# Expert tiles begun before the last records are scattered, and expert weights split during attention

## The chip, the cores and the metric

The kernel runs on one core of a Trainium2 chip, as one program with an instruction stream for each engine: TensorE (PE), VectorE (DVE), ScalarE (ACT), GpSimd (POOL) and SyncE (SP). The engines meet through semaphores. The metric is the time of one execution on the device in microseconds (us).

## What is computed

One layer of a transformer, in float32: causal attention with 16 heads of 64, then a mixture of 8 experts of which each token takes its best two. Input x is 8 sequences of 512 tokens of 128 numbers. Both halves stand behind a layer norm whose scale and shift come from a modulation vector per sequence, and both results go through a gate per sequence (ga, gb).

```python
h = _layernorm(x) * (1 + ca) + sa
x = x + ga * attention(h, W_K, W_Q, W_V, W_O)
h = _layernorm(x) * (1 + cb) + sb
x = x + gb * ffn(h, ...)

def ffn(xf, rw1, rb1, rw2, rb2, W1, b1, W2, b2):     # 4096 tokens, 8 experts
    score = relu(xf @ rw1 + rb1) @ rw2 + rb2
    gate = softmax(score where among the token's two best, else -inf)
    for e in range(8):
        y = relu(xf @ W1[e] + b1[e]) @ W2[e] + b2[e]  # 128 -> 512 -> 128
        out = out + gate[:, e:e + 1] * y
```

## The kernel before

Products in float32 are made of three products of halves: an operand a is split into a_hi (rounded) and a_lo = a - a_hi, and a_hi*b_hi + a_hi*b_lo + a_lo*b_hi is summed. So each operand needs a copy (hi) and a subtraction (lo) on some engine, and names come in pairs (h_hi, h_lo; r_hi, r_lo; pt_hi, pt_lo).

**Prepare** (0 to some 45 us) normalises x and splits the attention weights.

**Attention** (some 60 to 798 us) runs 32 turns, four per sequence, each with four blocks (s, u). A block makes scores, a softmax and the product with the values. POOL normalises the probabilities (L596) and once per turn adds the output of the turn before into `acc` (L602). SP loads weights per turn, writes doubled keys (`double_keys`: `k_twice`, `k_pad`), and fills the table `slots` in DRAM with empty records, one stretch per turn.

**mix_experts** has three stages. *Routing* goes round by round through the sequences (s = 2 to 10, a few sequences in flight): DVE adds the attention's result to x and takes the moments, POOL makes the power function of the norm (`ln_rstd` L169), DVE makes `ln_rows` (L177) and splits, PE turns and makes the router's hidden layer and scores, DVE copies the scores (`copy_scores` L1158), picks the two best experts of a group of sequences (`pick`, groups in `PICKS`), counts tokens per expert and finds each token's place (`find_slots`). Meanwhile SP loads the expert weights and POOL, ACT and DVE split them (`split_w2` on POOL; W1 into `hT`, which is free by then). A *record* is a token's 128 normalised numbers, its gate and its row number. POOL writes records into `slots` in DRAM, sorted by expert, by 64 indirect DMAs of 128 records (`scatter` L1026, two per 128 tokens): four of them before the last `ln_rstd`, the rest behind it.

*Tiles*: `slots` is then worked off in `EXPERT_TILES` = 39 tiles of 256 records, so many that any split over the experts fits. A table (`tile_tables`, DVE) says each tile's expert and first slot. SP loads, per tile i, the weights (`w1` from `hT`, L992), the biases (L997) and the records (L998). Ahead of tile 0's records SP waits for all 64 scatters; ahead of tile i's it waits, with `IN` = 6, until the answers of tile i-6 have landed:

```python
if i == 0:
    sp.wait_ge(scattered, CHOICES * TILES * 16)
if i >= IN:
    sp.wait_ge(answered[(i - IN) % OUT], ((i - IN) // OUT + 1) * HALVES * 16)
```

PE turns a tile (a pair of transposes, L1400), multiplies by W1; ACT makes the relu (L1146); POOL casts r_hi in two halves (L1069); DVE makes r_lo (L1307); PE multiplies by W2 two tiles later; DVE scales by the gate and adds the bias. POOL writes the answers to the DRAM table `answers` by two indirect DMAs per tile (L1078), each tile's behind a wait until those of the tile before have landed:

```python
if m:
    pool.wait_ge(answered[(m - 1) % OUT], ((m - 1) // OUT + 1) * HALVES * 16)
```

Empty records carry a row number behind the 8192 used rows, so their answers land in spare rows.

*The end*: SP loads the two answers of each token (16 transfers of 256 KB, L1006), POOL adds them (L1082), DVE multiplies by the gate (L1314) and adds x (L1318), SP stores (L1009) in runs of 512 bytes. The gate rows `gate_b` come from a matrix product at the end of routing.

Each engine works in the order in which its instructions are written; nothing reorders them.

## Time and profile before

| what | us |
|---|---|
| median of 3 runs | 1149.45 (1146.28 to 1152.22) |
| the profiled execution | 1146.4 |
| its span, first to last instruction | 1144.6 |

| engine | busy us | share of the span |
|---|---|---|
| PE | 991.9 | 87% |
| DVE | 909.7 | 79% |
| ACT | 790.0 | 69% |
| POOL | 554.0 | 48% |

Times in the rows below are microseconds from the start of the profiled execution. A row of the timeline gives the start, the length, the engine, the line, the operation, what it writes and reads, how many stand together, and in brackets how long the engine had been idle and what released it. "SPq" is SP issuing a transfer. The granted clock of TensorE is a share of its full speed. An engine's share over the whole span is a mean over stages with different limits, so it is read stage by stage.

### The profile page before, as it was taken

To read this page: it belongs to the slowest core of one execution; us is meant where nothing else is said; L and a number is where in the kernel's file an instruction comes from. 1 tells how busy PE (TensorE), PEld (TensorE's weight loads), DVE (VectorE), ACT (ScalarE), POOL (GpSimd) and SP (SyncE) were. 2 spreads that over 40 slices of the span, in tenths; PEclk is the share of its full clock that TensorE was granted. 3 is DMA by queue.
4 is the path that set the end of the run, shared out by engine and by line. 5 is a ranking of instruction groups with operands and counts; after the bars stand their busy time and mean duration, and the time that the engine had idled before them with its cause. 6 is when DMAs were issued, how large, how long until landed. Compare 5 with 4: busy or idle time off the path is not lost. (4 is left out here: it accounts for less than half of the span.)

```text
span 1144.6 us, 26379 instructions
## 1 busy us (share of the span) xinstructions
PE 991.9 (87%) x6585; PEld 890.6 (78%) x6585; DVE 909.7 (79%) x2554; ACT 790.0 (69%) x2018; POOL 554.0 (48%) x845
## 2 busy tenths in 40 slices
PE   4499999999999999999999999998977208999960
PEld 4389999999999999999999999997433108988860
DVE  6789898989898989898989898988875306777755
ACT  2488888888888888888888888886744005555530
POOL 4234444444444444444444444444537765777764
PEclk9799999999999999999999999999988659999985
DMA  7244353435353444353444344431412216656626
GB/s 171 83 131 124 114 140 98 122 116 137 101 138 101 135 122 119 101 154 104 119 119 130 109 119 119 126 87 34 124 28 63 70 64 208 213 206 209 208 91 225
DMA packets 102316, 142.58 MB, mean 125 GB/s; under 512 B 17944, under 2 KB 56736, under 8 KB 102272
## 3 DMA queue, kind: packets, MB, share of 16 engines
q1 hardware_dynamic: 94464, 130.59, 39.5%
q0 software_dynamic: 4544, 9.38, 2.4%
q10 hardware_dynamic: 3264, 2.10, 0.7%
q8 instruction: 18, 0.29, 0.1%
q14 instruction: 26, 0.21, 0.1%
HBM read 18.99 MB, written 28.64 MB: 42 GB/s over the span
## 5 line engine op out<-in xcount | busy, mean ns | idle before, releaser
L596 POOL TENSOR_SCALAR probs<-probs,inv_sum 128x512 f32<-128x512 f32 (+3 forms) x512 | 266.2, 533 | 427.3 <-DVE inv_sum L707 427.3
L664 ACT ACTIVATE probs<-probs,neg_max 128x512 f32<-128x512 f32 (+3 forms) x512 | 285.2, 567 | 4.8 <-DVE neg_max L722 3.2
L703 DVE TENSOR_TENSOR pt_lo<-ps_probsT,pt_hi 128x896 fp32r<-128x896 f32 (+1 forms) x256 | 207.9, 823 | 63.1 <-ACT pt_hi L643 59.6
L722 DVE CUSTOM_DVE_ANT_0 probs<-ps_scores,mask 128x512 f32<-128x512 f32 (+3 forms) x512 | 238.3, 484 | 12.0 <-PE ps_scores L796 5.7
L643 ACT ACTIVATE pt_hi<-ps_probsT 128x896 fp32r<-128x896 f32 (+1 forms) x256 | 166.7, 703 | 104.6 <-PE ps_probsT L818 104.5
L89 PE MATMUL ps_out<-pt_hi,v_hi 128*128 128x256 f32 (+2 forms) x512 | 166.6, 325 | 2.3 <-DVE pt_lo L703 2.2
L90 PE MATMUL ps_out<-pt_lo,v_hi 128*128 128x256 f32 (+2 forms) x512 | 165.8, 324 | 0.0
L91 PE MATMUL ps_out<-pt_hi,v_lo 128*128 128x256 f32 (+2 forms) x512 | 165.8, 324 | 0.0
L795 PE MATMUL ps_scores<-k_twice,q_both 128*128 128x256 f32 (+2 forms) x512 | 162.8, 329 | 1.8 <-DMA k_pad<-k_lo 1.2
L818 PE MATMUL ps_probsT<-ident,probs 128*128 128x128 f32 x1280 | 160.8, 272 | 0.5 <-POOL probs L596 0.5
L796 PE MATMUL ps_scores<-k_pad,q_both 128*128 128x256 f32 (+2 forms) x512 | 160.5, 324 | 0.0
L818 PEld LDWEIGHTS ps_probsT<-ident,probs 128*128 128x128 f32 x1280 | 143.9, 140 | 2.0 <-POOL probs L596 0.7
L795 PEld LDWEIGHTS ps_scores<-k_twice,q_both 128*128 128x128 f32 x512 | 97.0, 189 | 10.8 <-issue 1.4
L89 PEld LDWEIGHTS ps_out<-pt_hi,v_hi 128*128 128x128 f32 x512 | 96.4, 188 | 9.3 <-DVE pt_lo L703 3.4
L664 ACT ACTIVATION_READ_ACCUMULATOR probs<-probs,neg_max 128x1 f32 x512 | 103.6, 202 | 0.0
L796 PEld LDWEIGHTS ps_scores<-k_pad,q_both 128*128 128x128 f32 x512 | 96.6, 189 | 8.8
L91 PEld LDWEIGHTS ps_out<-pt_hi,v_lo 128*128 128x128 f32 x512 | 96.5, 188 | 5.9
L90 PEld LDWEIGHTS ps_out<-pt_lo,v_hi 128*128 128x128 f32 x512 | 96.2, 188 | 5.6
L1307 DVE TENSOR_TENSOR r_lo<-tile_relu,r_hi 128x512 fp32r<-128x512 f32 x78 | 64.3, 860 | 41.7 <-POOL r_hi L1069 41.7
L1078 POOL DMA_INDIRECT answers<-answer,tile_in x78 | 78.3, 1004 | 39.3 <-DMA answers<-answer,tile_in 27.2
L693 DVE TENSOR_TENSOR q_both<-ps_proj,q_both 64x512 fp32r<-64x512 f32 x128 | 88.2, 689 | 4.6 <-ACT q_both L630 0.6
L1133 ACT ACTIVATE h_hi<-ps_turn 128x256 fp32r<-128x256 f32 x39 | 15.0, 385 | 104.3 <-PE ps_turn L1400 104.3
(195 smaller groups left out, 2301.5 us busy)
## 6 DMA issues: line engine op xcount, KB each, us to landing
k_twice<-k_hi SPq DMA_DIRECT2D x256, 128.0 KB, 2.3
w_in<-hT SPq DMA_DIRECT2D x39, 512.0 KB
slots<-empty_records SPq DMA_DIRECT2D x32, 520.0 KB, 3.1
w_in<-aw SPq DMA_DIRECT2D x64, 256.0 KB, 2.3
k_pad<-k_lo SPq DMA_DIRECT2D x128, 128.0 KB, 2.4
tile_in<-slots SPq DMA_DIRECT2D x39, 130.0 KB, 2.3
h_in<-hT SPq DMA_DIRECT2D x8, 512.0 KB, 3.0
w_raw<-in_L_ffn_W SPq DMA_DIRECT2D x16, 256.0 KB, 2.9
```

Source lines behind the costliest of these rows:

```text
L89: nc.tensor.matmul(out, lhs_hi, rhs_hi, start=start, stop=False)
L90: nc.tensor.matmul(out, lhs_hi, rhs_lo, start=False, stop=False)
L91: return nc.tensor.matmul(out, lhs_lo, rhs_hi, start=False, stop=stop)
L596: nc.gpsimd.tensor_scalar(probs[u][:, at], probs[u][:, at], inv_sum[:, u, k:k + 1], 1.0, ALU.mult, ALU.mult).then_inc(normed, 1)
L643: nc.scalar.activation(pt_hi[:, a:b], ps_pt[:, a:b], ACT.Copy).then_inc(pt_hi_done, 1)
L664: nc.scalar.activation(probs[u][:, s_cols(qt)], probs[u][:, s_cols(qt)], ACT.Exp, bias=neg_max[:, u, k:k + 1], scale=-1.0, accum_out=row_s ...
L693: nc.vector.tensor_tensor(q_both[s][rows_of(1 - h), h, :], proj(1)[rows_of(h), :], f32(q_both[s][rows_of(h), h, :]), ALU.subtract).then_in ...
L703: nc.vector.tensor_tensor(pt_lo[:, a:b], ps_pt[:, a:b], f32(pt_hi[:, a:b]), ALU.subtract).then_inc(pt_lo_done, 1)
L722: nc.vector.tensor_tensor_reduce(probs[u][:, s_cols(qt)], ps_s[k % 2][:, 0:WIDTH[qt]], mask[:, S - WIDTH[qt]:S], -SM_SCALE, HUGE, ALU.add, ...
L795: nc.tensor.matmul(ps_s[k % 2][:, 0:cols], q_both[s][:, u, at], k_twice[s][:, u, 0:cols], start=True, stop=False)
L796: nc.tensor.matmul(ps_s[k % 2][:, 0:cols], q_both[s][:, u, at], k_pad[s][:, u, 0:cols], start=False, stop=True).then_inc(scored, 1)
L818: done = nc.tensor.transpose(ps_pt[:, at:at + P], probs[u][:, S_OFF[qt] + j * P:S_OFF[qt] + (j + 1) * P], ident[:])
```

## The change

1. **Early tiles.** The first `FULL_TILES` = 13 tiles are whole tiles of the first `EARLY` = 5 sequences: with 5120 records over 8 experts at least 13 tiles of 256 are full whatever the split. A first table (`whole_tiles`) gives them; SP waits for the 40 scatters of these sequences ahead of tile 0 and for the other 24 ahead of tile 13. The second table (`other_tiles`) and the slots of the last sequence are made by DVE inside the tile loop (i = 2 and 3). POOL issues the 24 late scatters among the answers. `PICKS` is regrouped so that a group ends at sequence 5.
2. **Expert weights** are loaded and split in 32 pieces during attention, one per turn (64 KB of W1 and of W2): SP loads (`load_piece`) and stores to DRAM (`store_piece`), POOL copies and subtracts (`split_piece`). In mix_experts w2 is loaded by one DMA, w1 per tile from DRAM. Tables of biases and gates are written to DRAM at the start of attention, so the bias columns, the gate's matrix product and all splits leave the routing.
3. **DVE's order in routing**: `copy_scores` and `find_slots` stand ahead of `ln_rows`.
4. **r_hi**: ACT makes the first half always, and the second half for the first 13 tiles; POOL keeps the second half of the other 26. r_hi and r_lo lie in `hT`, and w1 has four buffers (`W1S`).
5. **Answers** carry a bounds check that drops those of empty records, and no longer wait for the answers before.
6. **The end**: records get tokens in another order (128 in a row per tile), SP copies x to DRAM behind tile 2's load and loads it back behind tile 19's, laid out by tokens, and the output is stored in runs of 2 KB.
7. One PSUM buffer for the turned tile instead of two.

```diff
-PICKS = [(0, 2), (2, 4), (4, 6), (6, 7), (7, 8)]
+PICKS = [(0, 2), (2, 4), (4, 5), (5, 7), (7, 8)]
+EARLY = 5
+FULL_TILES = (CHOICES * EARLY * S - E * (TILE - 1) + TILE - 1) // TILE
...
+                weights=nc.dram_tensor("split_weights", (2, TURNS, P, 2 * P), F32, kind="Internal").ap(),
+                bias_rows=nc.dram_tensor("bias_rows", (E, P, BIASES), F32, kind="Internal").ap(),
+                gate_rows=nc.dram_tensor("gate_rows", (B, D), F32, kind="Internal").ap(),
+                rows=nc.dram_tensor("rows", (TOKENS, D), F32, kind="Internal").ap())
...
+            def load_piece(i):
+                wait(sp, piece_lo, i)
+                for kind, name in enumerate(("W1", "W2")):
+                    at = dram[name].rearrange("e a b -> (e a b)").rearrange("(n p c) -> n p c", p=P, c=P)
+                    sp.dma_start(piece[:, kind, :], at[bass.ds(i, 1)].rearrange("n p c -> p (n c)")).then_inc(piece_loaded, 16)
+            def store_piece(i):
+                sp.wait_ge(piece_lo, i + 1)
+                sp.dma_start(dram["weights"][:, bass.ds(i, 1), :, :].rearrange("k n p c -> p (k n) c"),
+                             f32(piece_split[:].rearrange("p k v c -> p k (v c)"))).then_inc(piece_stored, 16)
...
+            load_piece(0)
+            with nc.allow_non_contiguous_dma("tables of biases and gates"):
+                sp.dma_start(dram["bias_rows"][:, :, 0:D], dram["b2"].unsqueeze(1).to_broadcast([E, P, D])).then_inc(tables, 16)
+                sp.dma_start(dram["bias_rows"][:, :, D:BIASES].rearrange("e p k -> p e k"), keep["b1"][:]).then_inc(tables, 16)
+                sp.dma_start(dram["gate_rows"].rearrange("b d -> d b"), keep["mod"][:, GATE_B, :]).then_inc(tables, 16)
...
+                store_piece(i - 1)
+                load_piece(i)
...
+            def split_piece(i, part):
+                if part == 0:
+                    wait_apart(pool, piece_loaded, i * 32 + 32)
+                    wait(pool, piece_stored, i * 16)
+                    pool.nop(nofuse=True)
+                    nc.gpsimd.tensor_copy(piece_split[:, :, 0, :], piece[:]).then_inc(piece_hi, 1)
+                else:
+                    wait_apart(pool, piece_hi, i + 1)
+                    nc.gpsimd.tensor_tensor(piece_split[:, :, 1, :], piece[:], f32(piece_split[:, :, 0, :]), ALU.subtract).then_inc(piece_lo, 1)
...
+                        if s != u:
+                            split_piece(i, s)
...
+        w1 = [over_sequence(b).rearrange("p (f v n) -> p f v n", v=2, n=P) for b in range(W1S)]
+        r_hi, r_lo = ([over_sequence(W1S + 2 * v + q).rearrange("p (f n) -> p f n", f=FT) for q in range(2)] for v in range(2))
...
+            sp.dma_start(f32(w2[:]).rearrange("p e f v n -> p (e f) (v n)"), dram["weights"][1].rearrange("n p c -> p n c")).then_inc(w2_loaded, 16)
...
+                if i == 0:
+                    sp.wait_ge(hidden, W1S * FT)
+                    sp.wait_ge(table_ready, 2)
+                if i == FULL_TILES:
+                    sp.wait_ge(table_ready, 4)
...
-                sp.dma_start(f32(w1[i % W1S][:]), f32(hT[:, bass.ds(e, 1), :, :].rearrange("p a v n -> p (a v) n"))).then_inc(w1_in[i % W1S], 16)
+                sp.dma_start(f32(w1[i % W1S]).rearrange("p f v n -> p (f v n)"),
+                             dram["weights"][0].rearrange("(e n) p c -> e (n p c)", e=E)[bass.ds(e, 1), :].rearrange(
+                                 "a (p c) -> p (a c)", p=P)).then_inc(w1_in[i % W1S], 16)
...
-                    sp.wait_ge(scattered, CHOICES * TILES * 16)
+                    sp.wait_ge(scattered[0], CHOICES * EARLY * NT * 16)
+                if i == FULL_TILES:
+                    sp.wait_ge(scattered[1], CHOICES * (B - EARLY) * NT * 16)
...
+                if i == 2:
+                    sp.wait_ge(ln["rows"], B)
+                    sp.dma_start(dram["rows"].rearrange("(n p) d -> p n d", p=P), x[:]).then_inc(rows_stored, 16)
+                if i == FULL_TILES + IN:
+                    sp.wait_ge(rows_stored, 16)
+                    sp.dma_start(x[:].rearrange("p (b t) d -> p b (t d)", t=NT),
+                                 dram["rows"].rearrange("(b p t) d -> p b (t d)", p=P, t=NT)).then_inc(rows_loaded, 16)
...
-                sp.dma_start(dram["out"][:, tiles_of(b), :], x[:, tiles_of(b), :]).then_inc(stored, 16)
+                sp.dma_start(dram["out_rows"][:, b, :, :], x[:, tiles_of(b), :]).then_inc(stored, 16)
...
+                if b == B - 1:
+                    scatter_sequence(0)
                 ln_rstd(nc, pool, keep, ln, b, tiles_of(b))
...
-                if b == B - 2:
-                    for item in todo[:4]:
-                        scatter(*item)
-            for item in todo[4:]:
-                scatter(*item)
+                        nc.gpsimd.iota(records[:, k, :, AT_ROW:AT_ROW + 1].bitcast(I32), pattern=[[S, B], [P, NT]],
+                                       base=k * TOKENS, channel_multiplier=1)
+            for b in range(1, EARLY):
+                scatter_sequence(b)
+            late = [(b, t, k) for b in range(EARLY, B) for t in range(NT) for k in range(CHOICES)]
+            ready = 0
             for i in range(1, N + 3):
                 m = i - 1
-                if m < N:
-                    for half in range(2):
-                        at = slice(half * 2, half * 2 + 2)
-                        pool.wait_ge(t_rectified, m * FT + 2 * half + 2)
-                        wait(pool, t_y, (m - 1) * HALVES)
-                        nc.gpsimd.tensor_copy(r_hi[m % 2][:, at, :], t_relu[m % 2][:, at, :]).then_inc(t_rhi, 1)
+                if m < N and m >= FULL_TILES:
+                    pool.wait_ge(t_rectified, m * FT + FT)
+                    wait(pool, t_y, (m - 1) * HALVES)
+                    nc.gpsimd.tensor_copy(r_hi[m % 2][:, 2:FT, :], t_relu[m % 2][:, 2:FT, :]).then_inc(t_rhi[1], 1)
                 m = i - 3
                 if 0 <= m < N:
-                    if m:
-                        pool.wait_ge(answered[(m - 1) % OUT], ((m - 1) // OUT + 1) * HALVES * 16)
                     for j in range(HALVES):
                         pool.wait_ge(t_answer, m * HALVES + j + 1)
                         row = picked_up[m % IN][:, j, AT_ROW:AT_ROW + 1].bitcast(U32)
                         nc.gpsimd.indirect_dma_start(out=dram["answers"], out_offset=bass.IndirectOffsetOnAxis(ap=row, axis=0),
-                                                     in_=answer[m % OUT][:, j, :], in_offset=None).then_inc(answered[m % OUT], 16)
+                                                     in_=answer[m % OUT][:, j, :], in_offset=None, bounds_check=CHOICES * TOKENS - 1,
+                                                     oob_is_err=False).then_inc(answered[m % OUT], 16)
+                take = 2 * CHOICES if i < 3 else CHOICES
+                for b, t, k in late[:take]:
+                    g = [hi > b for lo, hi in PICKS].index(True)
+                    if g >= ready:
+                        pool.wait_ge(slots_ready, g + 1)
+                        pool.wait_ge(rows_copied, CHOICES * PICKS[g][1])
+                        ready = g + 1
+                    scatter(b, t, k)
+                late = late[take:]
...
+                        if f == 1 or f == 3 and m < FULL_TILES:
+                            act.wait_ge(t_rectified, m * FT + f + 1)
+                            wait(act, t_y, (m - 1) * HALVES)
+                            nc.scalar.copy(r_hi[m % 2][:, f - 1:f + 1, :], t_relu[m % 2][:, f - 1:f + 1, :]).then_inc(t_rhi[f // 2], 1)
...
                     add_and_measure(nc, vec, keep, s, ps_turn[0][:])
-                    ln_rows(nc, vec, keep, ln, s, s)
                 if 0 <= s - 1 < B:
                     ln_split(vec, keep, ln, s - 1)
-                if s == B + LAG:
-                    find_slots(group_ending(s - 4))
                 if b >= 0:
                     copy_scores(b)
-                    if s < B + LAG:
-                        split_w1_lo(b)
                 g = group_ending(s - 4)
-                if g is not None and s < B + LAG:
+                if g is not None:
                     find_slots(g)
+                if s < B:
+                    ln_rows(nc, vec, keep, ln, s, s)
+                if g == COUNTED[0]:
+                    whole_tiles()
                 if b >= 0 and group_ending(b) is not None:
                     pick(group_ending(b))
-            find_slots(len(PICKS) - 1)
-            tile_tables()
-            split_w1_lo(B - 1)
-            gate_columns()
 
             for i in range(N + 3):
+                if i == 2:
+                    find_slots(len(PICKS) - 1)
+                if i == 3:
+                    other_tiles()
...
+                if i == 1:
+                    position(len(PICKS) - 1)
+                if i == FULL_TILES + 2:
+                    pe.wait_ge(table_ready, 4)
```

POOL around the scatters and the first answers. Before (L1026 scatters, L1078 answers, L1069 casts r_hi, L169 power function of the norm):

```order
L169 TENSOR_TENSOR ln_rstd<-ln_var,ln_power 128x4
L1026 DMA slots<-records,slot 33024x130 x4
L169 TENSOR_TENSOR ln_rstd<-ln_var,ln_power 128x4
L1026 DMA slots<-records,slot 33024x130 x60
L1069 CAST r_hi<-tile_relu 128x512 x6
L1078 DMA answers<-answer,tile_in 8448x128 x2
L1069 CAST r_hi<-tile_relu 128x512 x2
L1078 DMA answers<-answer,tile_in 8448x128 x2
L1069 CAST r_hi<-tile_relu 128x512 x2
L1078 DMA answers<-answer,tile_in 8448x128 x2
```

and in the changed kernel (L1060, L1113 and L177 are the same steps):

```order
L1095 IOTA records 128x32 x2
L177 TENSOR_TENSOR ln_rstd<-ln_var,ln_power 128x4 x4
L1060 DMA slots<-records,slot 33024x130 x8
L177 TENSOR_TENSOR ln_rstd<-ln_var,ln_power 128x4
L1060 DMA slots<-records,slot 33024x130 x40
L1113 DMA answers<-answer,tile_in 8192x128 x2
L1060 DMA slots<-records,slot 33024x130 x2
L1113 DMA answers<-answer,tile_in 8192x128 x2
L1060 DMA slots<-records,slot 33024x130 x2
L1113 DMA answers<-answer,tile_in 8192x128 x2
L1060 DMA slots<-records,slot 33024x130 x2
```

Eight scatters now stand ahead of the last power function and 40 behind it; the last 16 stand in pairs among the answers, and the casts start behind them.

POOL in a turn of attention, from the second block on. Before (L596 normalises, L602 adds the turn before):

```order
L596 TENSOR_SCALAR probs<-probs,inv_sum 128x512
L596 TENSOR_SCALAR probs<-probs,inv_sum 128x384
L602 TENSOR_TENSOR acc<-turn_out,acc 128x512
L596 TENSOR_SCALAR probs<-probs,inv_sum 128x256
L596 TENSOR_SCALAR probs<-probs,inv_sum 128x128
L596 TENSOR_SCALAR probs<-probs,inv_sum 128x512
L596 TENSOR_SCALAR probs<-probs,inv_sum 128x384
L596 TENSOR_SCALAR probs<-probs,inv_sum 128x256
```

and in the changed kernel (L627 normalises, L633 adds):

```order
L627 TENSOR_SCALAR probs<-probs,inv_sum 128x512
L627 TENSOR_SCALAR probs<-probs,inv_sum 128x384
L633 TENSOR_TENSOR acc<-turn_out,acc 128x512
L640 CAST weight_split<-weight_piece 128x2x128
L627 TENSOR_SCALAR probs<-probs,inv_sum 128x256
L627 TENSOR_SCALAR probs<-probs,inv_sum 128x128
L627 TENSOR_SCALAR probs<-probs,inv_sum 128x512
L627 TENSOR_SCALAR probs<-probs,inv_sum 128x384
L643 TENSOR_TENSOR weight_split<-weight_piece,weight_split 128x2x128
L627 TENSOR_SCALAR probs<-probs,inv_sum 128x256
L627 TENSOR_SCALAR probs<-probs,inv_sum 128x128
```

The copy of a piece (L640) stands behind the addition and the subtraction (L643) five instructions later, each ahead of normalisations.

DVE in the round of routing of sequence 7 (the last with `ln_rows`). Before (L177 ln_rows, L205 splits for the router, L1158 copies scores, L1163 splits W1, L1211 onwards finds slots):

```order
L163 TENSOR_TENSOR ln_var<-ln_var,ln_gap 128x4
L177 TENSOR_SCALAR ln_rows<-x_rows,ln_mean,ln_rstd 128x128 x4
L205 TENSOR_TENSOR hT<-ln_cols,hT 128x512
L1158 COPY score<-ps_y 128x32
L1163 TENSOR_TENSOR hT<-w_raw,hT 128x512
L1211 TENSOR_TENSOR place<-ps_y,first_slot 128x64
L1215 TENSOR_TENSOR placed<-tops,place 128x64 x2
L1218 TENSOR_REDUCE slot_f<-placed 128x16
L1219 CAST slot<-slot_f 128x2x8
```

and in the changed kernel (L213 splits, L1195 copies scores, L1247 onwards finds slots, L185 ln_rows):

```order
L213 TENSOR_TENSOR hT<-ln_cols,hT 128x512
L1195 COPY score<-ps_turn 128x32
L1247 TENSOR_TENSOR place<-ps_turn,first_slot 128x64
L1251 TENSOR_TENSOR placed<-tops,place 128x64 x2
L1254 TENSOR_REDUCE slot_f<-placed 128x16
L1255 CAST slot<-slot_f 128x2x8
L1257 TENSOR_SCALAR gap<-gap_exp 128x8
L1259 RECIPROCAL records<-gap 128x8
L1260 TENSOR_TENSOR records<-gap_exp,records 128x8
L185 TENSOR_SCALAR ln_rows<-x_rows,ln_mean,ln_rstd 128x128 x4
L1220 TENSOR_REDUCE best<-score 128x4
```

The copy of the scores and the finding of slots moved ahead of ln_rows, and the split of W1 is gone.

## Rows read from the trace of the kernel before

**Rows 1.** Windows: start:end, length, busy (count) per engine, PEclk, DMA share, GB/s.
```profile
core 0: us, PE busy (x) PEld busy (x) DVE busy (x) ACT busy (x) POOL busy (x), PEclk, DMA share, GB/s
60.00:790.00 730.00, 727.55 (x4937) 680.08 (x4935) 652.22 (x1851) 625.11 (x1621) 304.27 (x540) 1.00 0.42 117
...
860.70:940.00 79.30, 28.31 (x94) 13.13 (x94) 26.38 (x114) 11.65 (x22) 59.75 (x60) 0.67 0.19 64
940.00:1100.00 160.00, 143.34 (x1113) 135.10 (x1114) 112.17 (x255) 88.83 (x262) 114.11 (x144) 0.97 0.59 203
...
1118.90:1144.60 25.70, 0.00 (x0) 0.00 (x0) 16.20 (x16) 0.00 (x0) 12.54 (x8) 0.50 0.73 245
```

**Rows 2.** The page's chain of work that ended last, by line.
```profile
POOL slots L1026 5%; POOL answers L1078 4%; POOL r_hi L1069 2%; DMA answers<-answer,tile_in 2%; DMA tile_in<-slots 1%; DVE r_lo L1307 1%; DVE acc L1314 1%; DVE x_rows L1318 1%; DVE ln_rows L177 1%; ACT tile_relu L1146 0%; DMA hT<-answers 0%; POOL ln_rstd L169 0%; PE ps_y L1342 0%; SPq L997 0%; PE ps_turn L1400 0%
```

**Rows 3.** Timeline of POOL: first scatter, first and last behind the power function.
```profile
849.34 1.28 POOL L1026 DMA_INDIRECT slots<-records,slot  x1 [0.19 <-issue]
...
860.72 1.09 POOL L1026 DMA_INDIRECT slots<-records,slot  x1 [0.20 <-issue]
...
937.50 0.96 POOL L1026 DMA_INDIRECT slots<-records,slot  x1 [0.30 <-issue]
```

**Rows 4.** Timeline of routing: DVE's ln_rows, PE's wait, the router's score products.
```profile
833.80 3.85 DVE L177 TENSOR_SCALAR ln_rows<-x_rows,ln_mean,ln_rstd 128x128 f32<-128x128 f32 x4 [1.12 <-POOL ln_rstd L169]
...
838.50 0.66 PE L1358 MATMUL ps_y<-running,ones 128*128 128x64 f32 x2 [7.17 <-DVE score L1158]
...
839.51 5.37 PE L1342 MATMUL ps_y<-relu,rw_sb 128*8 128x512 f32 x8
...
849.57 3.60 PE L1342 MATMUL ps_y<-relu,rw_sb 128*8 128x512 f32 x8
```

**Rows 5.** Timeline of tiles: loads, transposes of tiles, first answer, loads of answers.
```profile
939.88 0.50 SPq L997 DMA_DIRECT2D bias_in<-biases  x1
...
942.91 0.66 PE L1400 MATMUL ps_turn<-ident,tile_in 128*128 128x128 f32 x2 [38.14 <-DMA tile_in<-slots]
...
953.71 0.38 PE L1400 MATMUL ps_turn<-ident,tile_in 128*128 128x128 f32 x2
...
957.80 1.42 POOL L1078 DMA_INDIRECT answers<-answer,tile_in  x1 [0.16 <-issue]
...
993.66 0.38 PE L1400 MATMUL ps_turn<-ident,tile_in 128*128 128x128 f32 x2
...
1097.86 0.38 PE L1400 MATMUL ps_turn<-ident,tile_in 128*128 128x128 f32 x2
...
1118.89 0.33 SPq L1006 DMA_DIRECT2D acc<-answers  x1
```

**Rows 6.** Timeline of three rounds in the stage of tiles, PE and POOL.
```profile
1019.27 0.44 PE L1400 MATMUL ps_turn<-ident,tile_in 128*128 128x128 f32 x2 [0.90 <-DMA tile_in<-slots]
...
1023.08 0.38 PE L1400 MATMUL ps_turn<-ident,tile_in 128*128 128x128 f32 x2
...
1024.02 1.01 POOL L1078 DMA_INDIRECT answers<-answer,tile_in  x1 [0.40 <-DMA answers<-answer,tile_in]
...
1026.29 1.18 POOL L1069 CAST r_hi<-tile_relu 128x512 fp32r<-128x512 f32 x2
...
1031.89 0.44 PE L1400 MATMUL ps_turn<-ident,tile_in 128*128 128x128 f32 x2 [0.97 <-DMA tile_in<-slots]
```

**Rows 7.** Timeline of a block of attention: POOL normalises, PE transposes, DVE splits.
```profile
501.92 1.56 DVE L703 TENSOR_TENSOR pt_lo<-ps_probsT,pt_hi 128x896 fp32r<-128x896 f32 x2
...
504.48 0.83 POOL L596 TENSOR_SCALAR probs<-probs,inv_sum 128x256 f32<-128x256 f32 x2 [0.18 <-DVE inv_sum L707]
...
505.91 1.25 PE L818 MATMUL ps_probsT<-ident,probs 128*128 128x128 f32 x10
...
507.39 0.56 DVE L703 TENSOR_TENSOR pt_lo<-ps_probsT,pt_hi 128x384 fp32r<-128x384 f32 x1 [0.62 <-ACT pt_hi L643]
...
508.20 1.09 DVE L703 TENSOR_TENSOR pt_lo<-ps_probsT,pt_hi 128x896 fp32r<-128x896 f32 x1 [0.25 <-ACT pt_hi L643]
```

**Rows 8.** The view of DMA issues: line, queue, count, KB each, us to landing.
```profile
biases<-in_L_ffn_b SPq DMA_DIRECT2D x1, 512.0 KB, 6.9
```

219 lines of the change are left out of this document (94 added, 125 removed).

## The prediction

> **What bounds the kernel now.** I read the busy time by stretch first. Attention (60 to 790 us) keeps TensorE busy for 727.55 of 730 us at full clock [rows 1]; nothing that is hidden beside it can shorten it. Then come two stretches in which TensorE is not the limit: from 860.7 to 940 it is busy for 28.31 of 79.3 us while GpSimd (POOL) is busy for 59.75, and in the last 25.7 us it does nothing [rows 1]. The chain of work that ended last says who holds the end: POOL's scatters (L1026) 5% of the span, its answers (L1078) 4%, its casts r_hi (L1069) 2% [rows 2]. So I follow POOL in order of time. It issues 60 scatters from 860.72 to 937.50 [rows 3], 76.8 / 59 = 1.30 us each, one after the other, and the first tile of the experts is asked for at 939.88, 2.4 us after the last of them [rows 5]. The reader is to see that the expert stage starts when POOL ends, while everything else waits.
>
> In the stage of the 39 expert tiles I read the starts of TensorE's transposes T(i), one pair per tile. T(0) is at 942.91, T(13) at 993.66, T(38) at 1097.86, and the last answer has landed when SP goes on at 1118.89 [rows 5]. From T(13) to T(38) that is 104.2 / 25 = 4.17 us a tile. A tile that waits for nothing takes 3.81 (1019.27 to 1023.08 [rows 6]), which is TensorE's own work. What makes the mean longer is a ring: the load of tile i waits until the answers of tile i-6 have landed. T at 1019.27, POOL's first answer of that round at 1024.02 after 0.40 of waiting for older answers, its two casts behind the answers at 1026.29, and T at 1031.89 after 0.97 of waiting for its load: 12.62 us for three rounds [rows 6].
>
> **The early tiles, the large term.** The change starts 13 tiles when five sequences are scattered, which are 40 scatters and not 64. I work out when. In before, the first scatter is at 849.34 [rows 3], behind a round of routing in which TensorE waited 7.17 us for the copied scores [rows 4]. The scores stood on VectorE behind ln_rows, four instructions of 3.85 us together beside POOL's weight splits, and the scores' matmuls then ran at the lower clock, 5.37 us [rows 4]. The same matmuls take 3.60 in the next round [rows 4]. The new order copies the scores ahead of ln_rows, and no weight is split there. By the lengths of that round I get 2.3 us less ahead of the wait, a wait of about 2.3 instead of 7.17, and 1.8 from the clock: about 9 us. POOL's first scatter then comes at 839.7. It does eight (10.4 us), the one power function of the last sequence (to 851.4), and 32 more: the last starts at 851.4 + 31 x 1.30 = 891.7. The first tile is asked for 2.4 later, at 894.1 instead of 939.88, 45.8 us sooner. T(0) follows 3.0 later as it does now [rows 5]: 897.1.
>
> Not all of this is kept. From T(0) to T(3) it takes 10.8 us now, and from there to the first answer 4.1 [rows 5]. Behind tile 2 the change puts a copy of x, 2.1 MB, on SP's own queue, ahead of the loads of tile 3. No row has this copy. The bounds are 0 (other transfers slip by) and 2.1 MB at the rate of the last stretch, 245 GB/s at a share of 0.73 [rows 1], that is 336 GB/s or 6.3 us, and somewhat more, up to 8.5, because its pieces are 512 bytes. I take 6.5, near the upper end, for one queue is served in order. So T(3) is at 914.4 and the first answer at 918. VectorE's slot finding of the last sequence and its second table, some 25 small instructions, lie beside this wait; if the copy were quicker they would show, with up to 5 us, so the term hardly shrinks. Eight late scatters fill POOL's time before; it then idles until 918, because answers of tile 0 stand ahead of the next scatters in its order.
>
> From there POOL does two answers and two scatters a round for eight rounds: 8 x 4 x 1.30 = 41.6, longer than TensorE's 3.81. The last scatter starts at 958.2, SP waits for it ahead of tile 13 and asks at 960.6, and T(13) is at 963.6 instead of 993.66: **30.1 us less**. The ring does not bind here: it goes round in 12.62 for three tiles [rows 6], less than the 15.6 that POOL takes for three.
>
> The Trainium skill (DMA: Bandwidth & Descriptors, Queues, rings and completion order) says that a transfer is split over the rings of its queue, and each ring takes its descriptors in order. By that the copies of x delay the tile loads behind them by their whole length, which is the end I lean to; if it did not hold here, 1113 would be about 1106. No run here shows it yet.
>
> **The later tiles.** Of 25 tiles, ScalarE now makes the first half of r_hi, so POOL has one cast (about 0.6 of the 1.18 for two [rows 6]) and no longer waits 0.40 for older answers. The ring shortens from 12.62 to about 11.6, or 3.87 a tile, just over TensorE's 3.81; the other bound is 4.17 as now. ScalarE is busy for 88.83 of 160 us [rows 1], 2.3 for each of the 39 tiles; 0.6 more leaves it under TensorE's 3.81. 25 x 3.87 = 96.8. At tile 19 the copy of x comes back, 2.1 MB in 2 KB pieces: 6.3 us at the rate above. Transfers take 0.59 of the time in this stage [rows 1], so 1.6 us of each 3.85 is free: about 4 us are left over. Bounds 0 and 8. So 100.8 instead of 104.2: **3.4 less**. The expert weights come from DRAM and not from SBUF, the same bytes in the same 4 KB pieces; I price that at nothing, covered by a load that runs one tile ahead, and by up to the 0.30 a tile of the upper bound if it isn't.
>
> **The end.** From T(38) to the last landing it takes 21.0 us now [rows 5]. Each pair of answers then waits for the pair before to land. Without that, POOL has eight answers left, 10.4 us, from about 4 us after T(38) (4.1 at the first tiles); the last starts at 13.1, and lands 1 + 2.4 later: 16.5. **4.5 less.** In the tail the same additions on VectorE and POOL set the end; 2 KB pieces in the stores give perhaps **0.3**.
>
> **The splits moved into attention.** POOL gets a 128x256 copy and a 128x256 subtraction a turn, SP three transfers. The copy stands behind the addition, where POOL came to its next normalisation with 0.18 to spare (504.48). That ends at 505.31, and TensorE starts ten transposes at 505.91 that need its result only in the eighth, at 506.7 [rows 7]. So 0.5 us of delay is covered by 1.4. The subtraction takes POOL about 1 us of a turn of 22.8 (730 / 32), of which it idles 13.3: it is busy for 304.27 of 730 [rows 1]. I price both at nothing; if the cover were gone it is up to 0.5 us a turn, 15 us over 31 turns. Whether VectorE is slowed beside POOL: pt_lo of 896 and 384 columns takes 1.56 us beside POOL's work at 501.92, and 0.56 + 1.09 at 507.39 and 508.20 beside little [rows 7]. No slowing.
>
> The Trainium skill (SBUF — State Buffer, Who interferes with whom) says that a VectorE instruction with two SBUF inputs contends with a GpSimd instruction that reads SBUF, one with a single SBUF input does not. VectorE's work in attention reads PSUM and one SBUF tile. Were it blocked for POOL's whole new work, about 1 us a turn by half the lengths of the present splits, the result would be about 1144. The trace agrees with the rule, by the pt_lo rows named above.
>
> **At the start** SP issues five more transfers ahead of the keys of the second pair, among them 512 KB of biases; a 512 KB transfer of the same biases landed 6.9 us after its issue [rows 8]. Bounds 0 and 6.9. I take **2 more**, nearer to nothing, since transfers have room in this stage: a share of 0.42 [rows 1].
>
> **The sum.** -30.1 - 3.4 - 4.5 - 0.3 + 2.0 = -36.3 us. The profiled execution took 1146.4 (span 1144.6), so 1110.1; it was 3.05 below the median of the runs, 1149.45, and I put that back: **1113 us**.
>
> **Rivals.**
> The pace stays: loads of weights from DRAM or the ring hold the tiles at 4.17, +7.5, and both copies of x come in full, +2: 1123. For it: 0.59 of the transfer time is in use. Against: the ring loses a cast and a wait. 17%.
> Dearer answers: they now carry a bounds check that no row has. Nearest are the scatters, 1.30 each, and the present answers, two in 2.27 us (1024.02 to 1026.29 [rows 6]); I bound the extra at 0 and 0.3. With 0.3: 16 of them ahead of T(13), 4.8, then 0.2 a tile, 5, and 2.4 at the end: 1125. 10%. It could also save a little where empty rows are dropped.
> The change does not do what it says: the early tiles stand still, since POOL takes scatters and answers in one order, and answers of tile 0 some 10 us later (cold clock, tables of VectorE after the copy) move T(13) by as much: 1123. 6%.
> Better: the copies of x slip by (-7), the start is free (-2), 3.81 a tile (-1.5): 1103. 14%.
> Slower than before: attention. POOL waits in its own order for a piece of weights to land (L640), normalisations queue behind it, and TensorE waits for these. It decides from 36.3 / 31 = 1.2 us a turn; with 1.5 the time is 1160. For it: 0.18 of spare time at that place. Against: 1.4 of cover, and a piece that is asked for in the turn before. 4%.
> My forecast, within some 6 us of 1113, has 49%.
>
> **How the numbers follow.** The range runs from the better case to beyond the dear ones, 1101 to 1128; outside I leave 1 in 10 above and fewer below. About 0.5% is what a measurement of this kernel tells from no change. Only the slower case and a part of the rest above 1144 are not faster by more: faster 0.95, same 0.02, slower 0.03.
>
> **What would show it.** In the new profile: the turns of attention as long as now (22.8 us); the first tile asked for near 894; TensorE idle for some 7 us between T(2) and T(3); two answers and two scatters every 5.2 us until about 960; then 3.9 us a tile with one gap near tile 20; 16 us from T(38) to SP's loads of answers. The forecast is wrong if the turns grow, if scatters get slower beside tiles, or if tiles stay at 4.2.

## The result and the profile after

The changed kernel takes 1142.86 us (median of 13 runs, 1137.53 to 1148.03) beside 1147.37 for the kernel before (13 runs): a ratio of 0.995, 95% interval 0.9936 to 0.9963. The forecast was 1113 with a range of 1101 to 1128. The kernel got faster by 4.5 us where 36 were forecast: the sign is right, nearly nine tenths of the gain are missing, and the time is outside the range. The profiled execution took 1143.93, its span is 1142.2 against 1144.6. In it the terms of the sum stand so (T(i) are the transposes of tile i):

| stretch | before | after | change | forecast |
|---|---|---|---|---|
| attention to its last transposes (793.33 before) | 793.33 | 809.92 | +16.6 | +2.0 |
| from there to T(13) | 200.33 | 175.51 | -24.8 | -30.1 |
| T(13) to T(38) | 104.20 | 113.62 | +9.4 | -3.4 |
| T(38) to the loads of answers | 21.03 | 16.89 | -4.1 | -4.5 |
| these loads to the end | 25.71 | 26.26 | +0.6 | -0.3 |
| sum | | | -2.4 | -36.3 |

Two stretches carry the miss of 33.9 us: the start of attention (14.6) and the later tiles (12.8). The early tiles are 5.3 short.

**The start of attention.** Timeline of the changed kernel, SP's transfers ahead of the second pair of keys, and TensorE's scores that wait for these:

```profile
57.41 0.85 SPq L591 DMA_DIRECT2D bias_rows<-in_L_ffn_b  x1
58.31 2.02 SPq L592 DMA_DIRECT2D bias_rows<-b_sb  x1
60.37 1.86 SPq L593 DMA_DIRECT2D gate_rows<-mod  x1
...
65.03 8.01 SPq L564 DMA_DIRECT2D k_twice<-k_hi  x4
...
80.28 0.77 PE L838 MATMUL ps_scores<-k_twice,q_both 128*128 128x512 f32 x1 [13.48 <-issue]
```

SP needs 8.01 us to issue four transfers of keys that take it 2.41 at 51.02, and TensorE then stands still for 13.48. The windows of the changed kernel (columns as in [rows 1]) show what the transfer engines do in that time (the other rows are the 5.7 us behind the gap, attention behind these, and T(13) to T(38)):

```profile
63.00:70.00 7.00, 3.29 (x24) 2.50 (x22) 4.98 (x15) 4.66 (x12) 2.43 (x5) 0.93 1.20 35
...
80.30:86.00 5.70, 5.70 (x19) 5.22 (x20) 2.51 (x8) 1.41 (x4) 2.55 (x5) 0.50 0.00 0
...
86.20:790.00 703.80, 703.80 (x4782) 659.05 (x4781) 629.44 (x1776) 602.52 (x1562) 325.19 (x579) 1.00 0.49 136
...
985.43:1099.05 113.62, 94.52 (x750) 90.83 (x751) 69.57 (x174) 75.49 (x201) 72.17 (x72) 0.97 0.67 205
```

From 63 to 70 us they show a share of 1.20 and move 35 GB/s. The share counts packets as long as they are under way, and waiting ones with them: the packets under 512 B mostly take 0.01 us each, while packets of 1040 B, by which `slots` is filled, take up to 9.06 us, 0.05 being usual. Keys that are asked for in these 7 us land 11.5 us after their issue, and 2.3 in the kernel before (the medians). Behind the gap TensorE works at its lower clock (0.50) until 86 us, 19 instructions in 5.70 us where the kernel before does 38 in the same time: 13.48 us of standing still and some 2.9 of slower work are the 16.6. From 50 to 90 us the packets under 512 B went from 496 to 2392:

```profile
DMA packets 5850, 4.00 MB, mean 100 GB/s; under 512 B 2392, under 2 KB 4824, under 8 KB 5848
```

The Trainium skill (DMA: Bandwidth & Descriptors, Rules for kernel authors) says that a transfer whose last dimension isn't contiguous becomes one descriptor per element. For the table of gates the trace agrees: its 1024 numbers go in packets of 4 bytes. The bias columns, four numbers in a row each, go in 1024 packets of 16 bytes. Together they are 2048 pieces, and 1896 more small packets are counted. The row of 703.80 us answers to the first of [rows 1]: behind that gap TensorE is busy for every one of 703.80 us. The splits on POOL and SP's transfers of weights cost attention nothing, and pt_lo takes 823 ns on the mean in both kernels. That agrees with the rule on VectorE and GpSimd that the prediction took from the Trainium skill (SBUF — State Buffer, Who interferes with whom). In that section of the Trainium skill an instruction with one SBUF input is free of GpSimd only outside VectorE's 2-port modes; the prediction left the condition out. Not every such instruction is free of POOL here: four ln_rows, of one tensor input each, took 3.85 us beside POOL's splits [rows 4] and 1.11 in the next round, where POOL splits nothing.

**The tiles.** Timeline of the changed kernel, milestones that answer to [rows 5] (L1442 are the transposes, L1113 the answers, L1060 the scatters):

```profile
913.67 0.34 SPq L1033 DMA_DIRECT2D bias_in<-bias_rows  x1
916.61 0.66 PE L1442 MATMUL ps_turn<-ident,tile_in 128*128 128x128 f32 x2 [16.97 <-DMA tile_in<-slots]
933.97 0.69 PE L1442 MATMUL ps_turn<-ident,tile_in 128*128 128x128 f32 x2 [3.38 <-DMA tile_in<-slots]
937.13 1.00 POOL L1113 DMA_INDIRECT answers<-answer,tile_in  x1 [14.83 <-DVE answer L1351]
978.53 0.96 POOL L1060 DMA_INDIRECT slots<-records,slot  x1 [0.30 <-issue]
985.43 0.44 PE L1442 MATMUL ps_turn<-ident,tile_in 128*128 128x128 f32 x2 [2.96 <-DMA tile_in<-slots]
1011.02 0.44 PE L1442 MATMUL ps_turn<-ident,tile_in 128*128 128x128 f32 x2 [1.51 <-DMA tile_in<-slots]
1038.95 0.44 PE L1442 MATMUL ps_turn<-ident,tile_in 128*128 128x128 f32 x2 [2.22 <-DMA tile_in<-slots]
1099.05 0.44 PE L1442 MATMUL ps_turn<-ident,tile_in 128*128 128x128 f32 x2 [0.25 <-DMA tile_in<-slots]
1115.94 0.33 SPq L1050 DMA_DIRECT2D acc<-answers  x1
```

They are SP's first load of a tile, T(0), T(3), the first answer, the last scatter, T(13), T(19), T(24), T(38) and the loads of answers. POOL alternates answers and scatters as forecast, 41.4 us for eight rounds (978.53 - 937.13). T(24) to T(38) takes 60.1 us, 4.29 a tile where 3.87 was forecast.

One turn of the ring in the changed kernel, which answers to [rows 6]: T(25), POOL's cast, the answers of tile 22, the load of tile 28 that these let go, T(28):

```profile
1042.61 0.44 PE L1442 MATMUL ps_turn<-ident,tile_in 128*128 128x128 f32 x2
...
1046.17 0.61 POOL L1106 CAST hT<-tile_relu 128x512 fp32r<-128x512 f32 x1 [0.18 <-ACT tile_relu L1179]
1046.94 1.42 POOL L1113 DMA_INDIRECT answers<-answer,tile_in  x1 [0.16 <-issue]
1048.67 1.02 POOL L1113 DMA_INDIRECT answers<-answer,tile_in  x1 [0.31 <-issue]
...
1052.55 0.33 SPq L1033 DMA_DIRECT2D bias_in<-bias_rows  x1
1053.08 0.33 SPq L1034 DMA_DIRECT2D tile_in<-slots  x1
...
1056.58 0.44 PE L1442 MATMUL ps_turn<-ident,tile_in 128*128 128x128 f32 x2 [1.61 <-DMA tile_in<-slots]
```

The turn takes 13.97 us; in [rows 6] it took 12.62. Two more rows of that turn of the kernel before, the second answer and the load:

```profile
1025.34 0.96 POOL L1078 DMA_INDIRECT answers<-answer,tile_in  x1 [0.30 <-issue]
...
1027.86 0.49 SPq L997 DMA_DIRECT2D bias_in<-biases  x1
```

POOL has one cast and not two, but the answers now stand behind a cast that waits for ScalarE's relu, and the second comes no sooner: 6.06 us behind the transposes, 6.07 before. Then 3.88 us pass until SP may load the next tile, 2.52 before. The means of the twelve turns that begin with T(24) to T(35) show both sides (e9 is described below):

| us | before | changed | e9 |
|---|---|---|---|
| transposes to the second answer | 6.55 | 6.06 | 6.96 |
| second answer to SP's next load | 2.64 | 3.43 | 2.90 |
| that load to its transposes | 3.30 | 3.54 | 3.13 |
| turn of three tiles | 12.48 | 13.03 | 12.99 |

POOL's part gained 0.49, and more than that was lost between the issue of an answer and the next transposes. Who waits is told by the view of waits, 1020 to 1070 us (line, whom it waits for: us in total, times, longest):

```profile
PE ps_turn L1442 <- DMA tile_in<-slots: 11.3, 6, 5.7
POOL hT L1106 <- ACT tile_relu L1179: 15.1, 8, 6.7
SPq L1033 <- DMA answers<-answer,tile_in: 20.5, 10, 4.7
```

SP's load waits for landed answers ten times in these 50 us, 2.05 each on the mean. The longest waits of TensorE and POOL, 5.7 and 6.7, belong to the copy of x ahead of T(20).

### The profile page after: what moved, and what is told of

Same layout as the page of the kernel before. It is cut to its first block and busy times, and to the rows that moved or that the text cites. A ratio compares the mean times of both kernels' runs of the same rounds, so it can differ in the third digit from the quotient of the medians.

```text
span 1142.2 us, 26897 instructions
## 1 busy us (share of the span) xinstructions
PE 993.3 (87%) x6583; PEld 895.8 (78%) x6583; DVE 887.8 (78%) x2559; ACT 816.7 (72%) x2060; POOL 552.0 (48%) x841
## 3 DMA queue, kind: packets, MB, share of 16 engines
q1 hardware_dynamic: 115416, 147.92, 46.8%
## 5 line engine op out<-in xcount | busy, mean ns | idle before, releaser
L627 POOL TENSOR_SCALAR probs<-probs,inv_sum 128x512 f32<-128x512 f32 (+3 forms) x512 | 268.0, 537 | 408.9 <-DVE inv_sum L750 408.9
L707 ACT ACTIVATE probs<-probs,neg_max 128x512 f32<-128x512 f32 (+3 forms) x512 | 285.2, 567 | 18.6 <-DVE neg_max L765 16.9
L765 DVE CUSTOM_DVE_ANT_0 probs<-ps_scores,mask 128x512 f32<-128x512 f32 (+3 forms) x512 | 238.2, 484 | 27.7 <-issue 13.5
L838 PE MATMUL ps_scores<-k_twice,q_both 128*128 128x256 f32 (+2 forms) x512 | 163.6, 330 | 15.3 <-issue 13.5
L1113 POOL DMA_INDIRECT answers<-answer,tile_in x78 | 89.5, 1147 | 38.6 <-DVE answer L1351 21.1
L1359 DVE TENSOR_TENSOR hT<-tile_relu,hT 128x512 fp32r<-128x512 f32 x78 | 54.2, 694 | 43.6 <-ACT hT L1184 24.0
L740 DVE TENSOR_TENSOR v_lo<-ps_proj,v_hi 128x512 fp32r<-128x512 f32 x128 | 82.2, 683 | 0.0
```

What stands on the lines that cost most here:

```text
L627: nc.gpsimd.tensor_scalar(probs[u][:, at], probs[u][:, at], inv_sum[:, u, k:k + 1], 1.0, ALU.mult, ALU.mult).then_inc(normed, 1)
L707: nc.scalar.activation(probs[u][:, s_cols(qt)], probs[u][:, s_cols(qt)], ACT.Exp, bias=neg_max[:, u, k:k + 1], scale=-1.0, accum_out=row_s ...
L765: nc.vector.tensor_tensor_reduce(probs[u][:, s_cols(qt)], ps_s[k % 2][:, 0:WIDTH[qt]], mask[:, S - WIDTH[qt]:S], -SM_SCALE, HUGE, ALU.add, ...
L838: nc.tensor.matmul(ps_s[k % 2][:, 0:cols], q_both[s][:, u, at], k_twice[s][:, u, 0:cols], start=True, stop=False)
L1113: nc.gpsimd.indirect_dma_start(out=dram["answers"], out_offset=bass.IndirectOffsetOnAxis(ap=row, axis=0), in_=answer[m % OUT][:, j, :], in ...
```

## The experiments

Theory A: three tables in small pieces hold up attention's start. Theory C: the ring of six tile buffers sets the pace of the later tiles, and with it the copies of x and the late scatters show. Rivals: the pieces of expert weights at the start (B); an engine with more work in each tile, ScalarE or POOL (D). Times are medians; all but e7 have 4 runs, e7 has 5 and e9 10. The kernel before took 1146.14 to 1147.0 beside them and 1147.37 beside the changed kernel, so a difference to the changed kernel can be off by some us: by the ratios to the kernel before, e1 gains 13.8 us and not 14.8, e4 20.8 and not 23.2, e3 1.3 and not 4.9.

**e1: tables written at the end of attention.**

```diff
             load_piece(0)
-            with nc.allow_non_contiguous_dma("tables of biases and gates"):
-                sp.dma_start(dram["bias_rows"][:, :, 0:D], ...)
-                sp.dma_start(dram["bias_rows"][:, :, D:BIASES].rearrange("e p k -> p e k"), ...)
-                sp.dma_start(dram["gate_rows"].rearrange("b d -> d b"), ...)
...
             double_keys(2 * TURNS - 1, 1)
+            with nc.allow_non_contiguous_dma("tables of biases and gates"):
+                sp.dma_start(dram["bias_rows"][:, :, 0:D], ...)
+                sp.dma_start(dram["bias_rows"][:, :, D:BIASES].rearrange("e p k -> p e k"), ...)
+                sp.dma_start(dram["gate_rows"].rearrange("b d -> d b"), ...)
```

> The changed kernel, but the three transfers that write the tables of biases and gates stand behind the last doubled keys of attention and not ahead of the second pair's. Theory A (these three stand in SP's queue ahead of the second pair of keys, and TensorE's wait of 16.6 us in the first turn is theirs): the second block's transposes come at about 69.7 us as before the change, attention ends 16 us sooner, the time is about 1143 - 16 = 1127. Rival B (the wait comes from the pieces of expert weights that SP loads in the same place, or from the fill): the gap at 64 to 86 us stays, the time stays within 4 us of 1143.

1128.11 us (ratio to before 0.983, 0.9807 to 0.9853): 14.8 less than the changed kernel. The transposes of the second block start at 69.97 us (69.68 before the change). A holds, B falls.

**e2: the tables from ScalarE's queue.** The same three lines leave SP and stand here on ScalarE:

```diff
             for u in range(2):
                 for k in range(2):
                     make_hi(u, 0, 0, k)
+            with nc.allow_non_contiguous_dma("tables of biases and gates"):
+                act.dma_start(dram["bias_rows"][:, :, 0:D], ...)
+                act.dma_start(dram["bias_rows"][:, :, D:BIASES].rearrange("e p k -> p e k"), ...)
+                act.dma_start(dram["gate_rows"].rearrange("b d -> d b"), ...)
             loop(act, turn)
```

> The changed kernel, but the same three transfers are issued by ScalarE at the start of attention, behind its first copies of k, q and v, and not by SP. If the keys are late because they stand behind the tables in one queue (order), the keys land early and only the time that ScalarE needs to issue three transfers shows, up to about 5 us: 1127 to 1132. If they are late because the transfer engines are busy with the many small pieces, from whichever queue these come, the gap stays near 16 us and the time near 1143.

1136.75 us (0.9912, 0.9894 to 0.9929), between the two expectations. ScalarE stands still for 5.31 us while it issues the tables, and TensorE for 1.26 behind that. SP issues the keys in 2.43 us at 62.10, behind no table, but they land 10.5 us after their issue (the median), and TensorE's scores start at 77.85. Windows of e2:

```profile
63.00:70.00 7.00, 3.88 (x28) 3.06 (x26) 5.50 (x15) 5.74 (x16) 2.36 (x6) 1.00 1.16 87
```

The share is as high as in the changed kernel. Attention ends at 806.78, 3.1 us sooner than with the tables on SP, 13.5 later than before. So the order in SP's queue is at most a small part: the pieces delay transfers of another queue as well.

**e8: only the two tables of small pieces moved to the end.** As e1, but the first of the three lines (512 KB) stays at the start.

```diff
             double_keys(2 * TURNS - 1, 1)
+            with nc.allow_non_contiguous_dma("tables of biases and gates"):
+                sp.dma_start(dram["bias_rows"][:, :, D:BIASES].rearrange("e p k -> p e k"), ...)
+                sp.dma_start(dram["gate_rows"].rearrange("b d -> d b"), ...)
```

> The changed kernel, but of the three tables only the two that are written in pieces of 16 and 4 bytes stand at the end of attention; that of 512 KB (b2 for all partitions) stays ahead of the second pair's keys. Theory: the 2048 small pieces hold the transfer engines and are nearly the whole delay, so the time is 1128 to 1132. Rival: the 512 KB (6.9 us by itself in the kernel before) is a large part: 1134 to 1138.

1129.47 us (0.9845, 0.9829 to 0.9861), 1.4 above e1. The small pieces are 13.4 of the 14.8 us. The 1.4 of the 512 KB are not clear of noise (the intervals of e1 and e8 overlap); in the two traces attention ends 2.2 us apart.

**e3: no copies of x.**

```diff
-                if i == 2:
...
-                    sp.dma_start(dram["rows"].rearrange("(n p) d -> p n d", p=P), x[:]).then_inc(rows_stored, 16)
-                if i == FULL_TILES + IN:
...
-                    sp.dma_start(x[:].rearrange("p (b t) d -> p b (t d)", t=NT), ...)
...
-                out_rows=out.rearrange("b (p t) d -> p b t d", p=P),
+                out_rows=out.rearrange("b (t p) d -> p b t d", p=P),
...
-                        pattern=[[S, B], [P, NT]], base=k * TOKENS, channel_multiplier=1)
+                        pattern=[[S, B], [1, NT]], base=k * TOKENS, channel_multiplier=NT)
```

> The changed kernel without its part 6: x isn't copied to DRAM and back, records get their rows in the order of before, and the output is stored in runs of 512 bytes. Theory A (both copies stand in SP's queue ahead of tile loads, and these wait for their length): T(0) to T(3) falls from 17.4 us to some 11, T(19) to T(24) from 27.9 to some 21, in all about 13 less at the last tile, and the end grows by at most 1: about 1131. Since POOL paces the early tiles, some of the first 6.5 could come back as waiting for scatters. Rival B (the copies slip by, and the later tiles are slow for another reason): T(19) to T(24) stays over 25, and the time within 4 us of 1143.

1137.98 us (0.9939, 0.9919 to 0.9959), 4.9 less, where some 12 were expected; the interval overlaps that of the changed kernel (0.9936 to 0.9963), so the whole is not clear of noise, and the places are read from the trace. T(0) to T(3) takes 14.5 us and not 17.4, T(19) to T(24) 22.5 and not 27.9 (T(19) at 1007.35, T(24) at 1029.87). The copies cost 2.8 and 5.4 us in place, less than they take to land (11.7 and 9.3). The end, from the loads of answers, takes 25.8 us with runs of 512 bytes and 26.3 with those of 2 KB: the longer runs, for which x was copied, show no gain.

**e4: eight buffers of tiles.** The copy back of x stays behind tile 19.

```diff
-        IN, W1S, OUT = 6, 4, 4
+        IN, W1S, OUT = 8, 4, 4
...
```

> The changed kernel with eight buffers of loaded tiles and not six (the copy back of x stays behind tile 19). Theory C (the ring binds: the load of tile i waits for the landed answers of tile i-6): T(24) to T(38) falls from 4.29 us a tile to about 3.9, and tiles 13 to 24 gain as well: 8 to 10 us less, about 1134. Rival D (each tile is bound by an engine that now has more to do, ScalarE with its casts or POOL with dearer answers): 4.2 to 4.3 us a tile stay, within 3 us of 1143.

1119.69 us (0.9769, 0.9752 to 0.9786), 23.2 less, some twice what was expected. Windows of e4 from T(13) to T(38):

```profile
979.48:1074.12 94.64, 91.33 (x750) 91.13 (x751) 68.70 (x174) 75.50 (x201) 71.83 (x73) 0.97 0.80 247
```

94.64 us and not 113.62, with ScalarE and POOL as busy in all as in the changed kernel (75.50 and 71.83 beside 75.49 and 72.17): the ring was the bound, and D falls. Most of these tiles stand 3.53 us apart, which is less than the 3.81 that the prediction took for TensorE's own work. T(12) comes at 963.67 and T(13) at 979.48, behind the last scatter:

```profile
963.67 0.27 PE L1442 MATMUL ps_turn<-ident,tile_in 128*128 128x128 f32 x1
...
979.48 0.47 PE L1442 MATMUL ps_turn<-ident,tile_in 128*128 128x128 f32 x1 [12.08 <-DMA tile_in<-slots]
```

**e6: eight buffers, and the late scatters ahead of the answers.**

```diff
+            for b, t, k in late:
...
+                scatter(b, t, k)
             for i in range(1, N + 3):
...
-                for b, t, k in late[:take]:
...
-                    scatter(b, t, k)
-                late = late[take:]
```

> The changed kernel with eight buffers, and POOL issues all 24 late scatters ahead of the first answers, not two between each two pairs. With eight buffers alone T(12) came at 963.7 and T(13) at 979.5, 15.8 us later, behind the last scatter at 974.2. Theory: T(13) waits for scatters that stand behind answers in POOL's order. With all of them first the last one starts near 942, answers start then and catch up at 2.6 us a tile, T(13) comes some 10 to 12 us sooner: about 1108. Rival: answers that start 9 us later hold tiles 8 to 12 through the ring, and T(13) gains less than 4 us: 1116 or more.

1107.67 us (0.9659, 0.9644 to 0.9674), 12.0 below e4. The last scatter starts at 940.98 and T(13) at 970.80.

**e11: the same order of scatters with six buffers**, the diff shown for e6 alone.

> The changed kernel (six buffers) with the 24 late scatters ahead of the first answers. If T(13) waits for scatters that stand among answers, it comes sooner here too, since answers that follow each other every 2.6 us catch up: T(13) at 970 to 975 and not 985.4, later tiles as slow as now: 1128 to 1133. If the ring of six binds the early tiles more than the scatters do, tiles 6 to 12 come later by as much: within 4 us of 1143.

1137.69 us (0.992, 0.9893 to 0.9946), between the two expectations. T(13) comes at 974.84, 10.6 sooner (2.4 of it since attention ended at 807.53 there), but T(38) only 4.9 sooner (1094.11): with six buffers the later tiles give half of it back.

**e5: eight buffers in the kernel before.**

```diff
-        IN, W1S, OUT = 6, 3, 4
+        IN, W1S, OUT = 8, 3, 4
```

> The kernel before, with eight buffers of loaded tiles and not six, and nothing else. If the ring of six was what held its tiles at 4.17 us, the pace falls to what POOL's two casts and two answers with their waits take, 3.85 to 4.0, which is 4 to 8 us less over 25 tiles: 1138 to 1143. If POOL's wait for the answers of the tile before is the tighter bound, the pace stays near 4.1 and the time within 3 us of 1147.

1163.97 us (1.015, 1.0133 to 1.0167), 17 slower: neither expectation held. Waits of e5, 1020 to 1070 us:

```profile
PE ps_y L1421 <- DVE r_lo L1307: 6.6, 5, 2.3
POOL answers L1078 <- DMA answers<-answer,tile_in: 7.1, 8, 2.3
POOL answers L1078 <- DVE answer L1299: 3.6, 4, 2.7
```

TensorE no longer waits for tiles, but for r_lo (0.3 in the kernel before in the same stretch). r_lo needs POOL's casts, and these stand behind the wait for landed answers.

**e10: the changed kernel with eight buffers and that wait put back.**

```diff
-        IN, W1S, OUT = 6, 4, 4
+        IN, W1S, OUT = 8, 4, 4
...
+                    if m:
+                        pool.wait_ge(answered[(m - 1) % OUT], ((m - 1) // OUT + 1) * HALVES * 16)
                     for j in range(HALVES):
```

> The changed kernel with eight buffers, and the wait for the answers of the tile before put back (the bounds check stays). Theory: eight buffers made the changed kernel faster by 23 us and the kernel before slower by 17, since in the latter POOL, with this wait and two casts, stood in a chain with TensorE's second product. With the wait back the pace is 4 us a tile or more and not 3.53, and the end is 4 us longer: 1130 to 1142. Rival (the wait doesn't matter, the slower time came from the three buffers of w1 or the two casts): within 4 us of 1120.

1166.53 us (1.0179, 1.0151 to 1.0207), 46.8 above e4, by this one wait. T(13) to T(38) takes 126.0 us. Waits of e10, 1020 to 1070 us:

```profile
PE ps_y L1469 <- DVE hT L1361: 8.5, 8, 2.0
POOL answers L1115 <- DVE answer L1353: 9.2, 4, 2.9
POOL answers L1115 <- DMA answers<-answer,tile_in: 8.7, 6, 1.8
```

The same three as in e5 (hT at L1361 is r_lo): POOL waits for a landing, so its cast is late, so TensorE's second product is late, so POOL waits for the answers made from it. The order of these waits is read from the code; that the wait for a landing is what costs the time is shown, since e4 and e10 differ in nothing else.

**e9: six buffers, that wait put back as in e10, and no bounds check** (part 5 undone; `answers` has its spare rows again).

```diff
+                    if m:
+                        pool.wait_ge(answered[(m - 1) % OUT], ((m - 1) // OUT + 1) * HALVES * 16)
...
-                                                     in_=answer[m % OUT][:, j, :], in_offset=None, bounds_check=CHOICES * TOKENS - 1,
-                                                     oob_is_err=False).then_inc(answered[m % OUT], 16)
+                                                     in_=answer[m % OUT][:, j, :], in_offset=None).then_inc(answered[m % OUT], 16)
```

> The changed kernel with its part 5 undone: no bounds check, spare rows for the answers of empty records, and each tile's answers behind a wait until those of the tile before have landed. If that wait cost what the prediction said (0.40 a tile in the ring, 4.5 us at the end) and the check costs nothing, the time grows by 5 to 15 us: 1148 to 1158. If the bounds check made answers dearer (1.15 us a piece by the trace against 1.00 before), part of it comes back, and the time stays within 4 us of 1143.

1148.2 us (1.0021, 1.0002 to 1.004), 5.3 above the changed kernel. T(13) to T(38) takes 114.1 us, as in the changed kernel (113.6), and T(38) to the loads of answers 20.7 and not 16.9: with six buffers the part gains at the end alone. In the ring POOL's part gets longer by 0.90 us a turn with the wait, and what follows it shorter by 0.94 (6.96, 2.90 and 3.13 against 6.06, 3.43 and 3.54 in the table above).

**e12: answers ahead of the cast on POOL.**

```diff
-                m = i - 1
-                if m < N and m >= FULL_TILES:
...
-                    nc.gpsimd.tensor_copy(r_hi[m % 2][:, 2:FT, :], t_relu[m % 2][:, 2:FT, :]).then_inc(t_rhi[1], 1)
                 m = i - 3
...
                 late = late[take:]
+                m = i - 1
+                if m < N and m >= FULL_TILES:
...
+                    nc.gpsimd.tensor_copy(r_hi[m % 2][:, 2:FT, :], t_relu[m % 2][:, 2:FT, :]).then_inc(t_rhi[1], 1)
```

> The changed kernel (six buffers), and POOL issues a round's answers ahead of its cast, not behind it. In the trace a pair of answers that DVE has made waits behind a cast which waits for ScalarE's relu. If that lengthens the ring, the pace of tiles 24 to 38 falls from 4.29 to some 3.9: about 1134. If the cast then comes too late for r_lo and TensorE's second product, the time stays at 1143 or grows.

1166.85 us (1.0182, 1.0159 to 1.0204), 24 slower. Tiles come every 5.5 us. Waits, 1020 to 1070 us:

```profile
PE ps_y L1467 <- DVE hT L1359: 14.0, 9, 2.0
POOL answers L1108 <- DVE answer L1351: 23.6, 9, 2.6
```

POOL now waits for answers which wait for a product that needs the cast behind them: its order closes a loop. So e12 does not show what the place behind the cast costs the ring; the other order is worse.

**e7: what helped, together.** The diffs of e1, e3, e4 and e6 in one kernel.

> The changed kernel with the tables of biases and gates written at the end of attention, without the copies of x (rows and stores in the order of before), with eight buffers of loaded tiles and with the late scatters ahead of the answers. If the causes add up: 1143 less 15 (tables), 23 (buffers), 11 (late scatters) and 5 (copies of x), about 1089. If they hide each other, 1095 to 1105.

1086.39 us (5 runs, 1083.86 to 1086.85), ratio to before 0.9463 (0.9448 to 0.9478). By the single steps it would be 1142.9 - 14.8 - 23.2 - 12.0 - 4.9 = 1088.0: they add up, as far as medians tell. Windows of e7 from T(13) to T(38):

```profile
953.73:1042.06 88.33, 88.33 (x752) 88.33 (x751) 68.95 (x175) 75.70 (x202) 73.05 (x74) 1.00 0.77 235
```

TensorE is busy for all of it, 3.53 us a tile: this stage now stands on TensorE as attention does. The weights come from DRAM here too, and don't show.

## Why the prediction was wrong, point by point

**At the start: the step that failed.** The prediction took "2 more, nearer to nothing", bounded by 0 and 6.9 from a transfer of 512 KB. It priced the five transfers by their bytes. Measured are 16.6 in the trace and 14.8 by e1, 13.4 of them from 20 KB in 2048 pieces (e8). No row named in the prediction held a transfer in pieces of 4 or 16 bytes, so the 6.9 of the 512 KB was no upper bound. The share of 0.42 that was to leave room is a mean over all of attention; from 63 to 70 us it is 1.20.

**The later tiles: the other step that failed.** "The ring shortens from 12.62 to about 11.6" took 1.0 off POOL's cast and wait and left the rest of the turn as it was. The mean turn went from 12.48 to 13.03. POOL's part lost 0.49: ScalarE makes relu and half of r_hi in turn, POOL's cast stands behind its relu, and the answers behind the cast. What the prediction held fixed grew by 1.03: 0.79 from the second answer to SP's next load and 0.24 from there to the transposes. Which wait binds was read rightly (SP's load waits for the answers of tile i-6; eight buffers end it, e4), only the new length was not. The copy back was put at 4 us; e3 gives 5.4. Without it, some 4 of the 9.4 us are the ring's, where 7.5 less were forecast.

"TensorE's own work" of 3.81 a tile was wrong as well: 3.53 (e4, e7). The row it came from (1019.27 to 1023.08) had no wait for a tile, but POOL's round of two casts and two answers was as long (3.83, from the cast at 1022.46 to that at 1026.29), so it was no free tile.

**The early tiles: the main mechanism was right, its size 5.3 short.** Net of the 16.6 at the start, the first scatter comes at 843.0 (forecast 839.7, though 849.34 less the 9 is 840.3), T(0) at 900.0 (897.1), the first answer at 920.5 (918), T(13) at 968.8 (963.6). The routing gave 6.3 of the 9 that the new order of VectorE was to give. T(0) to T(3) took 17.4, as forecast (17.3), by luck as far as the copy of x goes: it was put at 6.5 and is 2.8 (e3), and 14.5 are there without it, where 10.8 were before. The prediction had said that VectorE's tables would show in its place; no run tests whether the 3.7 are theirs. "The ring does not bind here" was wrong for tiles 7 to 12 (T(12) at 978.71, and 963.67 in e4), and it is where the 5.3 went: with eight buffers (e4) T(13) comes 170.3 us behind attention's last transposes (979.48 - 809.20), as forecast (170.2), with six 175.5. That the sum comes out there although the routing was 2.7 short is luck.

**The rule on order.** From the Trainium skill (DMA: Bandwidth & Descriptors, Queues, rings and completion order), by which each ring takes its descriptors in order, the prediction worked out that the copies of x delay the loads behind them by their whole length. For the loads the trace agrees: the first copy is issued at 920.04, takes 11.7 us to land, and T(3) comes 2.2 behind that; the second is issued at 1009.22, takes 9.3, and T(20) comes 1.9 behind it. But a late load is not a late tile: only 2.8 and 5.4 us are lost in place (e3), and TensorE stands still for 3.38 and 5.66. And one queue is not all, since keys came late from SP's queue when the tables stood in ScalarE's (e2).

**The end: right.** T(38) to the loads of answers fell by 4.1 us (forecast 4.5), and it is the wait: with it and the bounds check it takes 22.95 us (e10), with the check alone 16.82 (e4), both with eight buffers. The tail behind it was to give 0.3 and took 0.6 more.

**Attention and the splits: right.** TensorE is busy for 703.80 of 703.80 us.

**The rivals.** "The pace stays" came nearest: 4.54 us a tile on the mean from T(13) on. It was given 4.17 as its upper bound, the present pace, as if an edit that lightens one engine could only shorten a ring. Dearer answers did come, but not from the bounds check, as that rival had it: an answer takes POOL 1147 ns on the mean in the changed kernel and 1004 before, 1022 with the check and the wait (e10), 1008 with the check and no cast ahead of it (e12), 1005 with the wait and no check (e9). The extra is in the first answer of a pair, where that stands right behind a cast: 1.42 us in the turn shown, 1.01 in [rows 6]. An answer takes 3.3 us to land (2.9 before); with the check in e10 and e12, in which tiles follow more slowly, it takes 2.7.

**What stays open.** Where eight buffers with the wait lose time is shown (e5, e10). Why that chain comes out longer than the same chain with six buffers, in which tiles arrive later, is not. Why answers and loads take longer to land in the changed kernel's ring is not shown either: no run puts the expert weights alone back into SBUF (e9 has them in DRAM too, and shorter landings). Nor is it shown why packets behind the small pieces wait for so long, and whether the fill of `slots`, which stands between them and the keys, is needed for it.

## What to carry to other kernels

Price a transfer by its pieces first and by its bytes second, and ask what stands behind it on all queues: 20 KB in pieces of 4 and 16 bytes cost this kernel some 13 us. When a step leaves an engine inside a ring, follow the ring's whole new turn, with what the remaining step then waits for and with the landings, before its length is written down; and try one buffer more before rebuilding a stage, since here the one line with IN = 8 was worth 23 us. The same line made kernels slower by 17 us and more where an engine waits, in its own order, for a landing ahead of work that others need.

## What was not expected of the hardware

- Transfers in small pieces on ScalarE's queue delay keys on SP's queue nearly as much as on the same queue: the keys land 10.5 and 11.5 us after their issue (2.3 before), and attention ends at 806.78 and 809.92 us, at 793.73 without them (e1).
- The clock: the granted clock was 1.00 from 86 to 790 us, and 1.00 in e7's tiles from T(13) on, where TensorE never idles. In the changed kernel's tiles, where it waited, the mean was 0.97. The long stops were paid twice: behind 13.48 us of standing still it was 0.50, the lower of its two levels, for 5.70 us, and around T(20), behind 5.66, it was 0.50 from 1019.27 to 1023.08.
